# Scan layer of a four-layer network: the PSUM banks of the spread B, the products and the decays, and the steps of GpSimd

## The chip, the cores and the metric

One NeuronCore of a Trainium2 chip. The metric is the device time of one execution in microseconds, from the first to the last instruction with what little lies around it. The text calls the engines TensorE (PE in the profile, its weight loads PEld), VectorE (DVE), ScalarE (ACT), GpSimd (POOL) and SyncE (SP).

## What is computed

Four layers follow each other on an input of 2 x 64 x 64 x 256 in float32: attention, a convolution with Fourier units, a selective scan in four directions, and a whitening by groups. The change is in the third. Cut to what matters:

```python
proj = x @ W_in.T; hs, gate = split(proj)              # 4*2 sequences of 4096, I = 512
hs = silu(causal_conv4(hs) + conv_b)
dt_r, Bm, Cm = split(hs @ W_x.T)                       # N = 16 states
dt = softplus(dt_r @ W_dt.T + b_dt); A = -exp(A_log)
def step(state, inp):                                  # along the 4096 positions
    dA = exp(dt_t[:, :, None] * A)
    state = dA * state + dt_t[:, :, None] * B_t[:, None, :] * u_t[:, :, None]
    y = einsum('bin,bn->bi', state, C_t)
out = ((ys + hs * Dp) * silu(gate)) @ W_out.T
```

## The kernel before

The four layers are four blocks of instructions, one after the other. The function `mamba` is the scan layer. It takes the 8 sequences in chunks of T = 512 positions, 64 chunks in all, the first and the last written out and the 62 between them in a hardware loop of two chunks per turn (`every_chunk`). The channels lie on the partitions in four blocks of 128.

A chunk has 32 steps. Step k is one state n = k % 16 for two channel blocks (q = k // 16 picks the pair). For each of the two blocks j a step needs four things of 128 x 512:

- the decay exp(dt * A), by ScalarE (`decay`, L1185, into SBUF tile da, three steps ahead, AHEAD = 3);
- B of that state on all partitions, times dt*u (tile du). TensorE spreads B over the partitions with one matmul (`spread`, L1033, into p_b, two PSUM banks, two steps ahead, SPREAD_AHEAD = 2), and VectorE multiplies (`times_b`, L1283, into p_x, two PSUM banks, one for each j);
- the scan along the 512 positions, by VectorE (`scan`, L1301), into the ring h of four, from a start value `carry`;
- the product with C of that state (`times_c`, L1351, GpSimd, both j in one instruction of 128 x 1024), whose C comes from DRAM by a broadcasting DMA of SyncE; TensorE turns it and adds it onto y in PSUM (`add_y`, L1052, eight transposing matmuls, three steps late, Y_LAG = 3).

For eight of the 32 steps, POOLED = (2, 4, 6, 8, 10, 15, 17, 19), the work is shared out otherwise. GpSimd makes the product with B (L1342, three steps ahead, BU_AHEAD = 3, into one of two SBUF slots bu; B comes by a DMA of SyncE, issued one step ahead of the step), there is no spread, and ScalarE writes the decays into the free p_x (`decay_to_psum`, L1173). VectorE's scan then reads the decay from PSUM and the product from SBUF (L1294). The 24 other steps are called owned.

The order of each engine is written out by step k, and engines meet by counting semaphores:

- TensorE, body k: spread(k+2), add_y(k-3), then at most one piece of the next chunk's other matrix products (`piece`, L1021, L978). Pieces alternate between the two banks of p_w, which ScalarE empties in its body k+1. The list PIECES gives them: input projection at 0 to 3, convolution at 4 to 11, gated y at 12 and 13, XP (the projection to dt, B and C) at 14 and 15, output projection OUT0 at 16 and 17 and OUT1 at 18, dt at 19 to 22, gated y at 23 and 24, gate at 25 to 28. Steps 29 to 31 have none. At steps 18 and 19 a small matmul subtracts rounded parts of B. At steps 3 and 19, add_y opens with eight pairs of matmuls with a diagonal (L1047), after VectorE has read the y of the sixteen steps before (`read_y`, L1309, called READ).
- ScalarE, body k: decay_to_psum(k) if the step is pooled, carry_on(k-1) (L1191: the last state of the chunk becomes the start value of the next, after the scan of step k-1), emptying of the piece that ended in body k-1, decay(k+3), and at step 12 the silu of u and of the gate (each 128 x 2048, with a table load before them and one behind), at step 24 the logarithm of the softplus (likewise).
- VectorE, body k: READ at 3 and 19, times_b(k), scan(k).
- GpSimd, body k: times_c(k), the product for step k+3 if that is pooled, and at steps 25 to 31 one of the eight dt and du products for the next chunk (two at 31).
- SyncE, body k: the load of C for step k, once times_c of step k-4 has run, the load of B for k+1 if that is pooled.

p_x[j] is free for step k once scan j of step k-1 has run (s_scan). p_b's bank is free for owned step number i once both products of owned step i-2 have run (s_bu). XP waits for silu(u) and for ScalarE's copy out of its bank, which ScalarE issues behind both silus:

```python
if k + SPREAD_AHEAD < STEPS:
    spread(c, p, k + SPREAD_AHEAD)
elif not last:
    spread(c + 1, 1 - p, k + SPREAD_AHEAD - STEPS)
if k >= Y_LAG:
    add_y(c, p, k - Y_LAG)
```

Of the kernel before, what the change touches and what calls it, by code (L numbers as in the profile page):

```python
# [18 lines left out]
ALU = mybir.AluOpType  # L19
# [729 lines left out]
def mamba(nc, xn, w_inT, conv_w, conv_b, w_xT, split, w_dtT, b_dt, a_log, d_skip, w_outT, ident, pick, keep, bc, out):  # L749
# [31 lines left out]
    POOLED = (2, 4, 6, 8, 10, 15, 17, 19)  # L781
    OWNED = STEPS - len(POOLED)
    BU_AHEAD = 3
# [6 lines left out]

    SPLIT_AT = (18, 19)
# [3 lines left out]
    SPREAD_AHEAD = 2  # L795
# [23 lines left out]
    with ExitStack() as ctx:  # L819
# [23 lines left out]
        p_b, p_x = m.ps("b", [P, 2, T]), m.ps("x", [P, 2, T])  # L843
# [25 lines left out]
        def every_chunk(eng, body):  # L869
# [5 lines left out]
            body(NC - 1, 1, NC // 2 - 1, False, True)  # L875

# [77 lines left out]
        def _(pe):  # L954
# [70 lines left out]
            def spread(c, p, k):  # L1025
                if k in POOLED:
                    return
                i = owned(0, k)
                n = k % NS
                if k == 0:  # L1030
                    pe.wait_ge(s_parts, c + 1)
                pe.wait_ge(s_bu, c * (2 * OWNED) + (i * 2 + 2))
                nc.tensor.matmul(p_b[:, i % 2, :], pick_sb[:, n, :], parts[:, p, :], start=True, stop=True).then_inc(s_bb, 1)  # L1033
# [61 lines left out]
        def _(act):  # L1095
# [71 lines left out]
            def decay_to_psum(c, p, k):  # L1167

                K = c * STEPS + k
                for j in range(2):  # L1170
                    cb = 2 * (k // NS) + j
                    act.wait_ge(s_scan, K * 2 + (j + 1))
                    nc.scalar.activation(p_x[:, j, :], dt[:, p, cb, :], ACT.Exp,  # L1173
                                         scale=a_sb[:, cb * NS + k % NS:cb * NS + k % NS + 1]).then_inc(s_dx, 1)

            def decay(c, p, k):
                if k in POOLED:
                    return
                K = c * STEPS + k
                if k % NS == 0:  # L1180
                    act.wait_ge(s_dt, c * IB + (2 if k == 0 else 4))
                at_least(act, s_scan, K * 2 + -4)
# [25 lines left out]
            def body(c, p, half, first, last):  # L1208
                nc.scalar.copy(keep_now[:, 1 - p:2 - p], keep_sb[:, bass.ds(c + 1, 1)]).then_inc(s_keep, 1)
                act.wait_ge(s_keep, c + 1)  # L1210
                for k in range(STEPS):
                    if k in POOLED:
                        decay_to_psum(c, p, k)
                    if k >= CARRY_LAG:
                        carry_on(c, p, k - CARRY_LAG)
                    elif not first:
                        carry_on(c + -1, 1 - p, STEPS + k - CARRY_LAG)
                    if k == 0 and not last:
# [36 lines left out]
        def _(dve):  # L1255
# [12 lines left out]
            dve.sem_inc(s_bu, 4)  # L1268
# [4 lines left out]
            def times_b(c, p, k):  # L1273
                if k in POOLED:
                    return
                K = c * STEPS + k
                if k % NS == 0:
                    dve.wait_ge(s_du, c * IB + (2 if k == 0 else 4))
                q = k // NS
                dve.wait_ge(s_bb, owned(c, k) + 1)  # L1280
                for j in range(2):
                    dve.wait_ge(s_scan, K * 2 + (j + 1))
                    nc.vector.tensor_tensor(p_x[:, j, :], du[:, p, 2 * q + j, :], p_b[:, owned(0, k) % 2, :], ALU.mult).then_inc(s_bu, 1)  # L1283

            def scan(c, p, k):
# [3 lines left out]
                if k in POOLED:  # L1289
                    i = pooled(0, k)  # L1290
                    dve.wait_ge(s_bp, pooled(c, k) + 1)
                    for j in range(2):
                        dve.wait_ge(s_dx, c * (2 * len(POOLED)) + (i * 2 + j + 1))
                        nc.vector.tensor_tensor_scan(h[:, k % 4, j, :], p_x[:, j, :], bu[:, i % 2, j, :], carry[:, p, k, j:j + 1],  # L1294
# [619 lines left out]
```

## Time and profile before

| | |
|---|---|
| median of three runs | 9733.18 us (9725.85 to 9735.13) |
| the profiled execution | 9732.94 us |
| its span, first to last instruction | 9730.9 us |
| TensorE matmul busy | 8660.8 us (89%) |
| VectorE busy | 7602.7 us (78%) |
| GpSimd busy | 6833.2 us (70%) |
| ScalarE busy | 5680.4 us (58%) |
| mean granted TensorE clock | 0.903 of 2.4 GHz |

Shares of the span are averages over four layers with different limits, so they don't say what bounds the scan layer. That layer runs from about 2100 to 9252 us of the span, where the page's slices show VectorE and GpSimd at nine tenths or more. A timeline row of n instructions gives the time from the first start to the last end; VectorE's and ScalarE's instructions overlap their neighbour's end by about 0.1 us, so the cost of one is taken from start to start.

### The profile page before, as it was taken

The page shows a single profiled execution, that of the slowest core. Times are in us where ns is not written, and L with a number is a line of the kernel's source. Part 1 is how long each engine was busy: PE and PEld are TensorE (multiplying, and loading weights), DVE is VectorE, ACT ScalarE, POOL GpSimd, SP SyncE. Part 2 cuts the span into 40 slices and gives each one's busy share as a digit, 9 for nine tenths or more (in the row PEclk, how much of TensorE's full clock was granted, in tenths as well). Part 3 has the DMA queues.
Part 4 walks back from the last instruction along what each step waited for, and adds up shares of the span by engine and source line. Part 5 has one row for each costly group of instructions (what it writes and reads, how often), then busy time and mean ns, then how long its engine had stood idle before and what let it go on. Part 6 is the DMA issues. An engine that isn't in the chain of part 4 may idle for free. (4 is left out here: it accounts for less than half of the span.)

```text
span 9730.9 us, 147107 instructions
## 1 busy us (share of the span) xinstructions
PE 8660.8 (89%) x39146; PEld 5459.7 (56%) x39250; DVE 7602.7 (78%) x8838; ACT 5680.4 (58%) x10464; POOL 6833.2 (70%) x3380
## 2 busy tenths in 40 slices
PE   8999998978988998888898989888889889988778
PEld 2774676645555555555555555555555555555557
DVE  7005201249999999999999999999999999999955
ACT  1222122346667776667676676766667766677653
POOL 0000000139999999999999999999999999999941
PEclk9999999988899888989888898888988988898899
DMA  0000001433333333333333333333333333333342
GB/s 25 13 13 26 9 13 46 139 97 104 105 105 107 105 103 104 107 105 105 105 102 105 106 106 104 105 103 106 105 107 104 104 104 107 105 105 106 96 145 69
DMA packets 582831, 884.33 MB, mean 91 GB/s; under 512 B 57204, under 2 KB 242520, under 8 KB 580968
## 3 DMA queue, kind: packets, MB, share of 16 engines
q1 hardware_dynamic: 582039, 874.93, 29.0%
q8 instruction: 356, 5.83, 0.2%
q14 instruction: 436, 3.56, 0.1%
HBM read 778.24 MB, written 96.47 MB: 90 GB/s over the span
## 5 line engine op out<-in xcount | busy, mean ns | idle before, releaser
L1351 POOL TENSOR_TENSOR mm_hc<-mm_h,mm_c 128x1024 f32<-128x1024 f32 x2048 | 4808.6, 2364 | 543.1 <-DVE mm_h L1301 505.6
L1301 DVE TENSOR_TENSOR_SCAN mm_h<-mm_da,mm_carry,mm_p_x 128x512 f32<-128x512 f32 x3072 | 3755.1, 1264 | 0.0
L1052 PE MATMUL mm_p_y<-mm_ident,mm_hc 128*128 128x128 f32 x16384 | 2514.4, 304 | 120.9 <-POOL mm_hc L1351 69.2
L1052 PEld LDWEIGHTS mm_p_y<-mm_ident,mm_hc 128*128 128x128 f32 x16384 | 2064.2, 156 | 707.7 <-issue 566.0
L1283 DVE TENSOR_TENSOR mm_p_x<-mm_du,mm_p_b 128x512 f32<-128x512 f32 x3072 | 1947.2, 679 | 137.0 <-issue 69.9
L1185 ACT ACTIVATE mm_da<-mm_dt,mm_a 128x512 f32<-128x512 f32 x3072 | 2043.5, 715 | 12.6 <-POOL mm_dt L1332 2.6
L1294 DVE TENSOR_TENSOR_SCAN mm_h<-mm_p_x,mm_carry,mm_bu 128x512 f32<-128x512 f32 x1024 | 1253.0, 1265 | 261.8 <-POOL mm_bu L1342 149.7
L1342 POOL TENSOR_TENSOR mm_bu<-mm_du,mm_b 128x1024 f32<-128x1024 f32 x512 | 1210.7, 2365 | 2.1 <-DMA mm_b<-bc 1.8
L1173 ACT ACTIVATE mm_p_x<-mm_dt,mm_a 128x512 f32<-128x512 f32 x1024 | 703.3, 691 | 801.8 <-DVE mm_h L1301 801.8
L1033 PE MATMUL mm_p_b<-mm_parts,mm_pick 48*128 48x512 bf16 x1536 | 658.8, 429 | 493.4 <-DVE mm_p_x L1283 492.1
L1191 ACT ACTIVATE mm_carry<-mm_h,mm_keep_now 128x2 f32<-128x2 f32 x2047 | 590.3, 288 | 762.5 <-DVE mm_h L1301 607.6
L1033 PEld LDWEIGHTS mm_p_b<-mm_parts,mm_pick 48*128 48x128 bf16 x1536 | 144.4, 94 | 1572.6 <-DVE mm_p_x L1283 997.9
L1021 PE MATMUL mm_p_w<-mm_hs,mm_taps 128*128 128x512 f32 x2048 | 1014.9, 620 | 0.0
L234 PE MATMUL at_p_all<-at_v,at_probs 128*128 128x257 f32 x4096 | 931.1, 381 | 11.9 <-DVEq L305 11.9
L354 POOL COPY at_qnow<-at_qa 128x512 bf16 x16 | 9.8, 611 | 1254.5 <-PE at_p_all L220 658.3
L297 DVE RECIPROCAL at_recip<-at_p_all 128x4 f32<-128x4 f32 x16 | 2.9, 183 | 1106.8 <-PE at_p_all L234 1106.8
L234 PEld LDWEIGHTS at_p_all<-at_v,at_probs 128*128 128x128 f32 x4096 | 777.4, 190 | 152.3 <-ACT at_probs L342 19.6
L342 ACT ACTIVATE at_probs<-at_p_all 128x1024 f32<-128x1024 f32 x256 | 260.7, 1024 | 864.9 <-PE at_p_all L220 864.9
L1021 PE MATMUL mm_p_w<-mm_xn,mm_w_in 128*128 128x512 f32 x1024 | 540.2, 655 | 27.2 <-DVE mm_carry L1266 27.0
L1021 PE MATMUL mm_p_w<-mm_w_out,mm_yg 128*128 128x256 f32 x2016 | 478.6, 385 | 44.0 <-ACT mm_rest L1116 43.2
L1021 PEld LDWEIGHTS mm_p_w<-mm_hs,mm_taps 128*128 128x128 f32 x2048 | 366.5, 199 | 268.9 <-issue 268.9
L1021 PE MATMUL mm_p_w<-mm_w_in,mm_xn 128*128 128x512 f32 x1024 | 488.1, 600 | 1.7
(232 smaller groups left out, 9600.7 us busy)
## 6 DMA issues: line engine op xcount, KB each, us to landing
mm_c<-bc SPq DMA_DIRECT2D x2048, 256.0 KB, 3.2
mm_b<-bc SPq DMA_DIRECT2D x512, 256.0 KB, 3.5
xn<-fc_xn SPq DMA_DIRECT2D x256, 128.0 KB, 2.1
mm_xn<-xn SPq DMA_DIRECT2D x64, 512.0 KB, 4.5
mix<-mm_out SPq DMA_DIRECT2D x128, 256.0 KB, 3.4
co_xo<-mix SPq DMA_DIRECT2D x128, 256.0 KB, 2.8
at_xT<-in_xT SPq DMA_DIRECT2D x4, 2048.0 KB, 10.5
at_xnow<-in_x SPq DMA_DIRECT2D x16, 512.0 KB, 4.5
```

The costliest lines, as they stand in the source:

```text
L234: mm = nc.tensor.matmul(ps[:, 4 + g, 0:C + 1], probs[:, j % 2, r, g * P:(g + 1) * P], v_sb[:, jb, :], start=(jb == 0), stop=(jb == TILES - 1))
L1021: mm = nc.tensor.matmul(o, a, b, start=start, stop=stop)
L1033: nc.tensor.matmul(p_b[:, i % 2, :], pick_sb[:, n, :], parts[:, p, :], start=True, stop=True).then_inc(s_bb, 1)
L1052: mm = nc.tensor.matmul(y_block(tb, j), hc[:, k % HB, j, tb * P:(tb + 1) * P], ident_sb[:, :], is_transpose=True, start=False, stop=(k % N ...
L1173: nc.scalar.activation(p_x[:, j, :], dt[:, p, cb, :], ACT.Exp, scale=a_sb[:, cb * NS + k % NS:cb * NS + k % NS + 1]).then_inc(s_dx, 1)
L1185: nc.scalar.activation(da[:, k % 4, j, :], dt[:, p, cb, :], ACT.Exp, scale=a_sb[:, cb * NS + k % NS:cb * NS + k % NS + 1]).then_inc(s_da, 1)
L1191: nc.scalar.activation(carry[:, 1 - p, k, :], h[:, k % 4, :, T - 1], ACT.Copy, scale=keep_now[:, 1 - p:2 - p]).then_inc(s_carry, 1)
L1283: nc.vector.tensor_tensor(p_x[:, j, :], du[:, p, 2 * q + j, :], p_b[:, owned(0, k) % 2, :], ALU.mult).then_inc(s_bu, 1)
L1294: nc.vector.tensor_tensor_scan(h[:, k % 4, j, :], p_x[:, j, :], bu[:, i % 2, j, :], carry[:, p, k, j:j + 1], ALU.mult, ALU.add).then_inc(s ...
L1301: nc.vector.tensor_tensor_scan(h[:, k % 4, j, :], da[:, k % 4, j, :], p_x[:, j, :], carry[:, p, k, j:j + 1], ALU.mult, ALU.add).then_inc(s ...
L1342: nc.gpsimd.tensor_tensor(bu[:, i % 2, :, :], du[:, p, 2 * q:2 * q + 2, :], b_sb[:, i % BRING:i % BRING + 1, :].broadcast_to([P, 2, T]), A ...
L1351: nc.gpsimd.tensor_tensor(hc[:, k % HB, :, :], h[:, k % 4, :, :], c_sb[:, k % CRING:k % CRING + 1, :].broadcast_to([P, 2, T]), ALU.mult).t ...
```

## The change

Three edits that belong together:

1. The pooled steps are 3, 5, 8, 10, 12, 18, 21 and 24 instead of 2, 4, 6, 8, 10, 15, 17 and 19. The loads of B, GpSimd's products and the missing spreads move with them.
2. p_b and p_x, two banks each, become one ring p_q of four. Each use takes the next bank: a pooled step uses two (decay 0, decay 1), an owned step three (spread, product 0, product 1). That makes 24 x 3 + 8 x 2 = 88 uses a chunk, a multiple of four, so the banks repeat from chunk to chunk. A use waits for the last reader of the use four before it (`wait_slot`): for the products if that was a spread, for scan j if it was a product or a decay.
3. The order: spread is issued one step ahead (SPREAD_AHEAD = 1) instead of two, and decay_to_psum for step k+1 stands in ScalarE's body k, behind carry_on(k-1), instead of at the head of body k+1.

```diff
--- before.py
+++ after.py
@@ -778,8 +778,10 @@
                                   + [(GATE0 + i, (25 + i, 1)) for i in range(TB)])}
     PROLOGUE = [g for g in PIECES if g not in OLD and g not in OWN]
     CRING, BRING = 4, 2
-    POOLED = (2, 4, 6, 8, 10, 15, 17, 19)
+    POOLED = (3, 5, 8, 10, 12, 18, 21, 24)
     OWNED = STEPS - len(POOLED)
+    SLOTS = 4
+    USES = [(k, role) for k in range(STEPS) for role in ((0, 1) if k in POOLED else ("spread", 0, 1))]
     BU_AHEAD = 3
 
     def pooled(c, k):
@@ -787,12 +789,21 @@
 
     def owned(c, k):
         return c * OWNED + (k - sum(i < k for i in POOLED))
+
+    def slot(p, k, role):
+
+        return (p * len(USES) + USES.index((k, role))) % SLOTS
+
+    def used_last_by(k, role):
+
+        at = USES.index((k, role)) - SLOTS
+        return (0 if at >= 0 else -1,) + USES[at]
 
     SPLIT_AT = (18, 19)
     SILU_AT, LN_AT, READ_AT = 12, 24, 3
     DT_STEPS = (25, 26, 27, 28, 29, 30, 31, 31)
     AHEAD, CARRY_LAG = 3, 1
-    SPREAD_AHEAD = 2
+    SPREAD_AHEAD = 1
     HB, Y_LAG = 4, 3
 
     def count(c, g):
@@ -840,7 +851,7 @@
         c_sb, h, hc = m.sb("c", [P, CRING, T]), m.sb("h", [P, 4, 2, T]), m.sb("hc", [P, HB, 2, T])
         carry = m.sb("carry", [P, 2, STEPS, 2])
         yg, out_sb = m.sb("yg", [P, IB, T]), m.sb("out", [P, 2, 2, C])
-        p_b, p_x = m.ps("b", [P, 2, T]), m.ps("x", [P, 2, T])
+        p_q = m.ps("q", [P, SLOTS, T])
         p_y, p_w = m.ps("y", [P, 2, T]), m.ps("w", [P, 2, T])
 
         s_w, s_a, s_taps = m.sem("weights"), m.sem("a"), m.sem("taps")
@@ -873,6 +884,17 @@
                 body(i * 2 + 1, 1, i, False, False)
                 body(i * 2 + 2, 0, i + 1, False, False)
             body(NC - 1, 1, NC // 2 - 1, False, True)
+
+        def wait_slot(eng, c, k, role):
+
+            back, k0, role0 = used_last_by(k, role)
+            if back and isinstance(c, int) and c == 0:
+                return
+            c0 = c + back
+            if role0 == "spread":
+                eng.wait_ge(s_bu, c0 * (2 * OWNED) + (owned(0, k0) * 2 + 2))
+            else:
+                eng.wait_ge(s_scan, c0 * (2 * STEPS) + (k0 * 2 + role0 + 3))
 
         def at_least(eng, sem, v):
 
@@ -1025,12 +1047,11 @@
             def spread(c, p, k):
                 if k in POOLED:
                     return
-                i = owned(0, k)
                 n = k % NS
                 if k == 0:
                     pe.wait_ge(s_parts, c + 1)
-                pe.wait_ge(s_bu, c * (2 * OWNED) + (i * 2 + 2))
-                nc.tensor.matmul(p_b[:, i % 2, :], pick_sb[:, n, :], parts[:, p, :], start=True, stop=True).then_inc(s_bb, 1)
+                wait_slot(pe, c, k, "spread")
+                nc.tensor.matmul(p_q[:, slot(p, k, "spread"), :], pick_sb[:, n, :], parts[:, p, :], start=True, stop=True).then_inc(s_bb, 1)
 
             def y_block(tb, j):
                 at = (tb % 2) * 2 * P + j * P
@@ -1166,19 +1187,18 @@
 
             def decay_to_psum(c, p, k):
 
-                K = c * STEPS + k
                 for j in range(2):
                     cb = 2 * (k // NS) + j
-                    act.wait_ge(s_scan, K * 2 + (j + 1))
-                    nc.scalar.activation(p_x[:, j, :], dt[:, p, cb, :], ACT.Exp,
+                    wait_slot(act, c, k, j)
+                    nc.scalar.activation(p_q[:, slot(p, k, j), :], dt[:, p, cb, :], ACT.Exp,
                                          scale=a_sb[:, cb * NS + k % NS:cb * NS + k % NS + 1]).then_inc(s_dx, 1)
 
             def decay(c, p, k):
-                if k in POOLED:
-                    return
                 K = c * STEPS + k
                 if k % NS == 0:
                     act.wait_ge(s_dt, c * IB + (2 if k == 0 else 4))
+                if k in POOLED:
+                    return
                 at_least(act, s_scan, K * 2 + -4)
                 for j in range(2):
                     cb = 2 * (k // NS) + j
@@ -1209,12 +1229,12 @@
                 nc.scalar.copy(keep_now[:, 1 - p:2 - p], keep_sb[:, bass.ds(c + 1, 1)]).then_inc(s_keep, 1)
                 act.wait_ge(s_keep, c + 1)
                 for k in range(STEPS):
-                    if k in POOLED:
-                        decay_to_psum(c, p, k)
                     if k >= CARRY_LAG:
                         carry_on(c, p, k - CARRY_LAG)
                     elif not first:
                         carry_on(c + -1, 1 - p, STEPS + k - CARRY_LAG)
+                    if k + 1 in POOLED:
+                        decay_to_psum(c, p, k + 1)
                     if k == 0 and not last:
                         tail(c, 1 - p)
                     for at, g, i, n in issue_order(first, last):
@@ -1265,22 +1285,21 @@
             nc.vector.memset(hs[:, :, 0:TAPS - 1], 0.0).then_inc(s_taps, 1)
             nc.vector.memset(carry[:, 0, :, :], 0.0).then_inc(s_taps, 1)
             dve.wait_ge(s_taps, IB * TAPS + 5 + IB)
-            dve.sem_inc(s_bu, 4)
             dve.sem_inc(s_scan, 2)
             dve.sem_inc(s_yev, 1)
             dve.sem_inc(s_carry, STEPS)
 
             def times_b(c, p, k):
+                if k % NS == 0:
+                    dve.wait_ge(s_du, c * IB + (2 if k == 0 else 4))
                 if k in POOLED:
                     return
-                K = c * STEPS + k
-                if k % NS == 0:
-                    dve.wait_ge(s_du, c * IB + (2 if k == 0 else 4))
                 q = k // NS
                 dve.wait_ge(s_bb, owned(c, k) + 1)
                 for j in range(2):
-                    dve.wait_ge(s_scan, K * 2 + (j + 1))
-                    nc.vector.tensor_tensor(p_x[:, j, :], du[:, p, 2 * q + j, :], p_b[:, owned(0, k) % 2, :], ALU.mult).then_inc(s_bu, 1)
+                    wait_slot(dve, c, k, j)
+                    nc.vector.tensor_tensor(p_q[:, slot(p, k, j), :], du[:, p, 2 * q + j, :], p_q[:, slot(p, k, "spread"), :],
+                                            ALU.mult).then_inc(s_bu, 1)
 
             def scan(c, p, k):
                 K = c * STEPS + k
@@ -1291,14 +1310,14 @@
                     dve.wait_ge(s_bp, pooled(c, k) + 1)
                     for j in range(2):
                         dve.wait_ge(s_dx, c * (2 * len(POOLED)) + (i * 2 + j + 1))
-                        nc.vector.tensor_tensor_scan(h[:, k % 4, j, :], p_x[:, j, :], bu[:, i % 2, j, :], carry[:, p, k, j:j + 1],
+                        nc.vector.tensor_tensor_scan(h[:, k % 4, j, :], p_q[:, slot(p, k, j), :], bu[:, i % 2, j, :], carry[:, p, k, j:j + 1],
                                                      ALU.mult, ALU.add).then_inc(s_scan, 1)
                     return
                 i = owned(0, k)
                 for j in range(2):
-                    dve.wait_ge(s_bu, c * (2 * OWNED) + (i * 2 + j + 5))
+                    dve.wait_ge(s_bu, c * (2 * OWNED) + (i * 2 + j + 1))
                     dve.wait_ge(s_da, c * (2 * OWNED) + (i * 2 + j + 1))
-                    nc.vector.tensor_tensor_scan(h[:, k % 4, j, :], da[:, k % 4, j, :], p_x[:, j, :], carry[:, p, k, j:j + 1],
+                    nc.vector.tensor_tensor_scan(h[:, k % 4, j, :], da[:, k % 4, j, :], p_q[:, slot(p, k, j), :], carry[:, p, k, j:j + 1],
                                                  ALU.mult, ALU.add).then_inc(s_scan, 1)
 
             def read_y(c, p, q):
```

## Rows read from the trace of the kernel before

**Rows 1.** Windows: us, busy per engine (PE PEld DVE ACT POOL), clock, DMA share, GB/s.
```profile
2100.00:9200.00 7100.00, 6286.81 (x27985) 3816.39 (x27986) 6766.52 (x7244) 4946.44 (x8821) 6547.90 (x3055) 0.89 0.34 105
...
5057.00:5077.00 20.00, 20.00 (x108) 14.45 (x107) 19.11 (x20) 14.32 (x28) 17.61 (x8) 0.98 0.30 93
...
5078.00:5092.00 14.00, 14.00 (x38) 7.07 (x37) 14.00 (x16) 11.03 (x22) 9.27 (x5) 0.51 0.40 119
...
5092.00:5106.00 14.00, 14.00 (x65) 7.75 (x64) 14.00 (x17) 13.94 (x23) 12.60 (x8) 1.00 0.25 69
```
**Rows 2.** The page's costliest groups: line, counts, busy, mean, idle before and releaser.
```profile
L1294 DVE TENSOR_TENSOR_SCAN mm_h<-mm_p_x,mm_carry,mm_bu 128x512 f32<-128x512 f32 x1024 | 1253.0, 1265 | 261.8 <-POOL mm_bu L1342 149.7
```
**Rows 3.** Waits: engine and line, waited for, total us, times, longest.
```profile
DVE mm_h L1294 <- ACT mm_p_x L1173: 104.9, 66, 3.3
...
PE mm_p_w L1021 <- ACT mm_parts L1136: 36.3, 64, 0.8
```
**Rows 4.** Timeline of VectorE: start us, us, instructions [idle before <-releaser].
```profile
5003.14 1.27 DVE L1283 TENSOR_TENSOR mm_p_x<-mm_du,mm_p_b 128x512 f32<-128x512 f32 x2
...
5010.21 2.44 DVE L1294 TENSOR_TENSOR_SCAN mm_h<-mm_p_x,mm_carry,mm_bu 128x512 f32<-128x512 f32 x2
...
5012.56 1.20 DVE L1309 TENSOR_TENSOR mm_gate<-mm_gate,mm_p_y 128x1024 f32<-128x1024 f32 x1
...
5018.25 2.46 DVE L1294 TENSOR_TENSOR_SCAN mm_h<-mm_p_x,mm_carry,mm_bu 128x512 f32<-128x512 f32 x2 [0.94 <-POOL mm_bu L1342]
...
5045.01 1.26 DVE L1283 TENSOR_TENSOR mm_p_x<-mm_du,mm_p_b 128x512 f32<-128x512 f32 x2
...
5057.90 2.46 DVE L1294 TENSOR_TENSOR_SCAN mm_h<-mm_p_x,mm_carry,mm_bu 128x512 f32<-128x512 f32 x2 [2.19 <-ACT mm_p_x L1173]
...
5117.92 1.29 DVE L1283 TENSOR_TENSOR mm_p_x<-mm_du,mm_p_b 128x512 f32<-128x512 f32 x2 [2.19 <-issue]
```
**Rows 5.** Timeline of GpSimd in the same two chunks.
```profile
5003.86 2.41 POOL L1351 TENSOR_TENSOR mm_hc<-mm_h,mm_c 128x1024 f32<-128x1024 f32 x1
...
5011.13 4.69 POOL L1351 TENSOR_TENSOR mm_hc<-mm_h,mm_c 128x1024 f32<-128x1024 f32 x2
...
5116.26 2.35 POOL L1351 TENSOR_TENSOR mm_hc<-mm_h,mm_c 128x1024 f32<-128x1024 f32 x1
```
**Rows 6.** Timeline of ScalarE around step 12 of the first chunk.
```profile
5048.31 1.28 ACT L1152 ACT_TABLE_LOAD   x1
...
5049.60 1.91 ACT L1152 ACTIVATE mm_u<-mm_u 128x2048 f32<-128x2048 f32 x1
...
5051.42 1.90 ACT L1156 ACTIVATE mm_gate<-mm_gate 128x2048 f32<-128x2048 f32 x1
...
5053.41 0.56 ACT L1127 COPY mm_yg<-mm_p_w 128x512 f32<-128x512 f32 x1
```
**Rows 7.** Timeline of TensorE's matmuls in both chunks.
```profile
5054.10 3.50 PE L1021 MATMUL mm_p_w<-mm_u,mm_w_x 128*112 128x512 f32 x4 [2.09 <-ACT mm_yg L1127]
...
5179.63 3.72 PE L1021 MATMUL mm_p_w<-mm_w_out,mm_yg 128*128 128x256 f32 x16
...
5183.60 2.05 PE L1047 MATMUL mm_p_y<-mm_diag_d,mm_u 128*128 128x128 f32 x16
...
5195.27 0.60 PE L1033 MATMUL mm_p_b<-mm_parts,mm_pick 48*128 48x512 bf16 x1
...
5197.70 2.07 PE L1021 MATMUL mm_p_w<-mm_rest,mm_w_dt 16*128 16x512 f32 x2
...
5199.70 0.60 PE L1033 MATMUL mm_p_b<-mm_parts,mm_pick 48*128 48x512 bf16 x1
...
5208.54 0.39 PE L1033 MATMUL mm_p_b<-mm_parts,mm_pick 48*128 48x512 bf16 x1
...
5209.78 1.88 PE L1021 MATMUL mm_p_w<-mm_w_in,mm_xn 128*128 128x512 f32 x4
...
5211.60 0.39 PE L1033 MATMUL mm_p_b<-mm_parts,mm_pick 48*128 48x512 bf16 x1
```

## The prediction

> **What bounds the kernel now.** I read the windows first. In the scan layer's stretch VectorE (DVE) is busy 6766.52 us of 7100, TensorE 6286.81, GpSimd 6547.90, at a mean granted clock of 0.89 of 2.4 GHz [rows 1]. VectorE is therefore the bound there, and what it waits for is what can be won. The page's group for the scans of pooled steps shows 261.8 us of idle time ahead of L1294, 149.7 of it for GpSimd's product at L1342 [rows 2]; the waits give 104.9 us to ScalarE's decay in PSUM [rows 3]. Over 64 chunks that is 4.1 us per chunk.
>
> VectorE's timeline shows where they lie [rows 4]. A step of its own (two products, two scans) takes (5010.21 - 5003.14)/2 = 3.53 us, a pooled one 5012.56 - 5010.21 = 2.35, the gating of y (READ) 1.20. Waits: 0.94 before the pooled scan of step 4, with like ones at 6, 8 and 10; 2.19 before step 15; and 2.19 at the loop's turn, once in two chunks, which no edit touches. A chunk so costs 24 x 3.53 + 8 x 2.35 + 2 x 1.20 = 105.9 us of work, 4.1 of waits and 1.1 of the turn, 111.1.
>
> The first kind comes from GpSimd. Two steps, one pooled, cost VectorE 3.53 + 2.35 = 5.9 us, but GpSimd three operations of 4.69/2 = 2.35 each, 7.0 us. GpSimd also enters a chunk late: its last times_c starts 0.7 us after VectorE's step 0, then come the product for step 2 and a dt and a du piece, so that its times_c for step 0 starts at 5011.13, 8.0 us after step 0 began [rows 5]. In the other chunk of the pair VectorE's loop turn hands back 2.4 us of that (5116.26 against a step 0 at 5117.92). The second kind is ScalarE's: at step 12 it loads a table and does two silus (5048.31 to 5053.2) and then has to load the table of the exponentials again [rows 6], and the decay in PSUM of step 15 is queued behind it.
>
> **The change, part by part.** *Steps 3, 5, 8, 10, 12, 18, 21, 24.* The counts stay 24 and 8, so every engine issues the same instructions, SyncE the same loads; the b loads move with their steps, and their slots are released by the same GpSimd products. No busy time is added or removed. GpSimd in the chunk of the bad kind, from VectorE's step 0 at time 0: last times_c 0.7 to 3.0, dt and du to 5.6, times_c(0) to 8.0, the product for step 3 to 10.3, then 2.35 each: product for 5 at 17.2, for 8 at 26.5, for 10 at 33.4, for 12 at 40.4. VectorE wants them at 11.7 (after READ), 17.6, 27.1, 33.0 and 39.4 + that wait. Only steps 10 and 12 wait, 0.4 to 0.5 and 0.6 to 1.1 us: 1.3 together. In the other chunk GpSimd is 2.4 us further on and nothing waits. Left over: 32 x 1.3 = 42 us. Later pairs (18, 21, 24) are three steps apart: 9.4 us of VectorE against four times 2.35 = 9.4 of GpSimd, and GpSimd enters them idle.
>
> *Decays one step ahead.* A pooled step's decays now follow the carry of two steps earlier. The first wants the scan of step k-2, the second the products of step k-1: it is done about 1.9 us after VectorE began step k-1, 1.6 before it is wanted. What waits behind it on ScalarE is the emptying of p_w, and that has a whole step. No pooled step stands at 13 to 17, so step 12's silus delay no decay in PSUM; the decays of 13 to 15 in SBUF are ready before them and cover 2.35 + 3 x 3.53 = 12.9 us. The wait of 104.9 us goes, at a cost of nothing while that cover holds; without it, it would be the 2.19 of now.
>
> *The ring of four banks.* Use for use: spread(k+1) takes the bank that scan j=1 of step k-1 read last (behind a pooled step, scan 0 of the step before it). On VectorE the new waits are for its own earlier instructions, and cost nothing. On TensorE they do not. Before, TensorE's body k opens with spread(k+2), freed by the products of step k: almost six us before its use. After, it opens with spread(k+1), freed when VectorE's step k starts: it has 3.53 us, and ahead of it in the queue are add_y and the piece of body k-1. What TensorE may be late falls from two steps to about 2.5 to 3 us. Behind it wait VectorE's products directly.
>
> TensorE's bodies [rows 7]: at full clock 5211.60 - 5208.54 = 3.06 us with a spread (0.39), 2.7 without; spread and add_y together are 5209.78 - 5208.54 = 1.24, the piece 1.82. At half clock 5199.70 - 5195.27 = 4.43 with, 3.9 without. Full clock fits under both patterns (triple 8.8 of 9.4, pair 5.8 of 5.9). Half clock fits nowhere. And the clock falls each chunk in the dt pieces: 0.51 in 14 us, although TensorE was busy 20.00 us of the 20 before [rows 1].
>
> Walk from VectorE's step 12 at 0. ScalarE: carry, emptying, decay(15), table, silu of u, silu of gate, carry, copy of yg takes 0.2 + 0.6 + 1.3 + 1.3 + 1.8 + 1.8 + 0.2 + 0.5 = 7.7 to 8.2, by when the XP piece may start (the copy's bank is its own); now it starts at 5054.10, 9.1 after step 12's 5045.01. It takes 1.8 or, at half clock, 3.5 [rows 7]: body 15 so starts at 9.8 or, at half clock, 11.5, and spread(16) is done by 10.2 to 12.1, wanted at 12.9. Body 15 ends at 12.7 (14.4 in the half-clock case); body 16, whose spread waits for step 15's scan at 12.9 and whose OUT0 waits for ScalarE's copy of XP, at 16.0 (17.5); body 17 at 18.7 (20.2); body 18 with the first subtraction (one small matmul, as a spread) and OUT1 of 3.72 at 24.1 (25.5); body 19 with the diagonal of 2.05 and the first dt piece (half of its 2.07 at half clock) at 28.7 (30.1). All spreads up to here come before they are wanted. VectorE in the meantime goes through steps 16, 17 (3.53), 18 (2.35), READ, 19, 20 and 21 (2.35): its step 22 starts at 33.0, 23 at 36.5, 25 at 42.4. TensorE, with dt1's wait for ScalarE (36.3/64 = 0.6, [rows 3]) and half clock from there, has spread(22) at 32.3 to 33.3, spread(23) at 36.6 to 37.8, spread(25) at 43.9 to 45.0. VectorE waits 0 to 0.3, 0.1 to 0.9, 1.0 to 1.4: between 1.0 and 2.6 us, I take 1.8. After it the gate pieces run at full clock (1.00, [rows 1]) and TensorE gains 0.5 us a step. Steps 0 to 8 of the next chunk: step 0's body is at half clock and ends at about 5.7; spread(6) comes 0.4 us before it is wanted. I count nothing there. Price: 64 x 1.8 = 115 us.
>
> The kept bounds for TensorE's new wait: 0 (it stays at full clock) and 4.7 us per chunk (XP starts at 9.1 as now and takes 3.5, everything later shifted by it). I take 1.8 since the walk uses the new chain of ScalarE. A gain from it is excluded, as VectorE waits for no spread now.
>
> *Sum.* The profiled execution took 9732.94 us (0.24 under the median of the three): 9732.9 - 262 + 42 + 115 = **9628 us**.
>
> **The rivals.** *A, TensorE never holds VectorE:* 9732.9 - 262 + 42 = 9513. For it: full bodies fit, and TensorE has less idle time in front of step 12. Against it: the clock fell after 20 busy us of 20. By the Trainium skill, TensorE: Matmul & The Clock Gate, Part 1, "What's actually happening", the throttled state is the default and activity releases it, so denser work would keep the high clock; this case's 0.51 after the busy stretch does not agree. By that rule alone the time would be A's.
>
> *B, slower:* the one step of lead is too little where ScalarE lets XP start late. If XP starts at 9.1 after step 12 and at half clock, spread(16) has no slack, the READ of y waits 0.4 for add_y(15), and spreads 22, 23, 25 cost 1.9, 0.9 and 1.5: 4.7 per chunk, 9732.9 - 220 + 301 = 9814. It decides from 3.7 us per chunk up (64 x 3.7 = 237 > 220 + 17). For it: XP's row of now. Against: ScalarE then waited for TensorE's late convolution piece (its table load is at 5048.31, 3.3 after step 12), which the change brings forward.
>
> *C, a draw:* TensorE costs 3.1 to 3.7 per chunk, by a half clock that also holds in steps 0 to 8, where the slack is 0.4: 9711 to 9750.
>
> *D, the new steps don't spread GpSimd's load as the list says:* the waits move to 10 and 12 in both kinds of chunk, 64 x 1.6: 9628 + 60 = 9688; this lies in my range and on the same side.
>
> **Chances.** Forecast with D 0.47 (9570 to 9700), A 0.21, C 0.12, B 0.20. Faster by over 0.2% (19 us, about what a measurement of this kernel can tell from no change): 0.67; within: 0.12; slower 0.21. The range 9505 to 9770 takes in A, the forecast, C and the near edge of B.
>
> **What would show it.** Right: no wait of L1294 for L1173, a wait for L1342 of at most 60 us in all, at steps 10 and 12; new waits of L1283 for the spread (L1033), in the dt pieces, of about 115 us; GpSimd's and ScalarE's busy times unchanged; a chunk of VectorE about 109.5 us against 111.1. Wrong: waits of L1283 for the spread at steps 4 to 9 or above 240 us in all, a clock in the stretch under 0.86, or none at all with a clock of 1.00 in the dt pieces.

## The result and the profile after

The changed kernel takes 9578.11 us in the median of four runs (9575.37 to 9582.26), the kernel before 9729.51 (9725.75 to 9735.13): a ratio of 0.9844, 95% interval 0.9827 to 0.9861. The profiled executions differ by 9732.94 - 9582.26 = 150.7 us. Forecast were 105 us, 9628, in a range of 9505 to 9770.

The page's group of the products in the kernel before:

```profile
L1283 DVE TENSOR_TENSOR mm_p_x<-mm_du,mm_p_b 128x512 f32<-128x512 f32 x3072 | 1947.2, 679 | 137.0 <-issue 69.9
```

The page's rows of the changed kernel that answer to it and to [rows 2], with the products (L1301), the pooled scans (L1313) and the decays in PSUM (L1193, before L1173); then, from the waits, the two that matter:

```profile
PE 8676.1 (91%) x39250; PEld 5469.0 (57%) x39250; DVE 7599.4 (79%) x8838; ACT 5654.4 (59%) x10464; POOL 6837.9 (71%) x3380
...
L1301 DVE TENSOR_TENSOR mm_p_q<-mm_du,mm_p_q 128x512 f32<-128x512 f32 x3072 | 1951.5, 681 | 211.0 <-PE mm_p_q L1054 130.5
...
L1313 DVE TENSOR_TENSOR_SCAN mm_h<-mm_p_q,mm_carry,mm_bu 128x512 f32<-128x512 f32 x1024 | 1249.0, 1261 | 38.9 <-POOL mm_bu L1361 33.4
...
L1193 ACT ACTIVATE mm_p_q<-mm_dt,mm_a 128x512 f32<-128x512 f32 x1024 | 688.7, 683 | 91.9 <-DVE mm_p_q L1301 85.3
```

```profile
DVE mm_p_q L1301 <- PE mm_p_q L1054: 130.5, 137, 1.8
...
PE mm_p_w L1043 <- ACT mm_parts L1157: 56.3, 64, 0.9
```

No engine's busy time moved by more than 0.5%: VectorE has 7599 us for 7603. The 261.8 us of idle time ahead of the pooled scans are 38.9, and the wait for ScalarE's decay is gone. In its place the products wait for the spread, which they never did before. Of their 211.0 us, 64.2 are the start of the layer (67.1 of the 137.0 before) and 47.9 the loop's turn (69.9 before); the rest, 98.9, are waits for the spread. The 130.5 us of the waits' row are more than that because at 20 of the 30 turns the spread is named as well, with 32.2 us; these count as the turn here, since the turn takes no longer there than where nothing is named (1.6 us each).

To see at which step a wait lies, I summed the gaps of VectorE's timeline by step over all 64 chunks (gaps over 0.05 us; the first wait of the layer is left out). T is a product, P a pooled scan, R the READ of y, "turn" the first product after the hardware loop's branch:

```text
          turn  P4    P6    P8    P10   P12   P15    T6    T22   T23   T25  last R   sum
before    69.9  22.2  32.4  43.9  61.1   -    101.9   -     -     -     -     4.5   336
after     47.9   -     -     -     4.5  33.8   -     6.8   11.9  13.1  67.0   4.5   190
```

The chunk of the bad kind waits at steps 10 and 12 for GpSimd, the other nearly not at all (3.5 of the 38.3 us). The spread waits sit at 22, 23 and 25: 92.0 us. The layer runs from 2101.2 to 9103.0 us, 109.4 us a chunk, and before from 2101.7 to 9252.7, 111.7. The dt stretch of one chunk shows how the wait at 25 comes about. TensorE, then ScalarE, then VectorE, each as start us, us, instructions and [idle before <-releaser]:

```profile
5124.87 1.09 PE L1073 MATMUL mm_p_y<-mm_ident,mm_hc 128*128 128x128 f32 x8
5126.84 1.09 PE L1043 MATMUL mm_p_w<-mm_rest,mm_w_dt 16*128 16x512 f32 x2 [0.88 <-ACT mm_parts L1157]
5127.87 0.39 PE L1054 MATMUL mm_p_q<-mm_parts,mm_pick 48*128 48x512 bf16 x1
...
5129.28 2.07 PE L1043 MATMUL mm_p_w<-mm_rest,mm_w_dt 16*128 16x512 f32 x2
5131.28 0.60 PE L1054 MATMUL mm_p_q<-mm_parts,mm_pick 48*128 48x512 bf16 x1
...
5138.47 0.60 PE L1054 MATMUL mm_p_q<-mm_parts,mm_pick 48*128 48x512 bf16 x1
```

```profile
5122.78 1.46 ACT L1193 ACTIVATE mm_p_q<-mm_dt,mm_a 128x512 f32<-128x512 f32 x2
5124.98 0.69 ACT L1143 ACTIVATE mm_dt<-mm_p_w,mm_bdt 128x512 f32<-128x512 f32 x1 [0.74 <-PE mm_p_w L1043]
5125.56 0.68 ACT L1144 ACTIVATE mm_sp_e<-mm_p_w,mm_bdt 128x512 f32<-128x512 f32 x1
5126.13 0.57 ACT L1157 CAST mm_parts<-mm_p_w 48x512 bf16<-48x512 f32 x1
```

```profile
5122.25 1.26 DVE L1301 TENSOR_TENSOR mm_p_q<-mm_du,mm_p_q 128x512 f32<-128x512 f32 x2
...
5128.38 1.29 DVE L1301 TENSOR_TENSOR mm_p_q<-mm_du,mm_p_q 128x512 f32<-128x512 f32 x2 [0.17 <-PE mm_p_q L1054]
...
5139.20 1.29 DVE L1301 TENSOR_TENSOR mm_p_q<-mm_du,mm_p_q 128x512 f32<-128x512 f32 x2 [1.28 <-PE mm_p_q L1054]
```

Step 20 starts at 5122.25. ScalarE writes step 21's decays, stands 0.74 us until TensorE has ended the first dt piece, empties that piece with two activations, and only then copies parts (the bf16 parts of B that the spread reads) out of the bank of p_w that the second dt piece takes next. So that piece waits for the copy: 5126.84, 4.6 us into the step. Over chunks 2 to 61 that start is 4.35 us into the step in the mean. In the kernel before it is 4.61, so the piece is no later than it was; what is new is that the spreads behind it are due one step sooner. The next body is at half clock. spread(22) is done at 5128.3, spread(25) at 5139.07, and each holds VectorE.

### The profile page after: what moved, and what is told of

Its sections match the earlier page's. It is cut to its first block and busy times, and to the rows that moved or that the text cites. A ratio compares the mean times of both kernels' runs of the same rounds, so it can differ in the third digit from the quotient of the medians.

```text
span 9580.2 us, 147209 instructions
## 1 busy us (share of the span) xinstructions
PE 8676.1 (91%) x39250; PEld 5469.0 (57%) x39250; DVE 7599.4 (79%) x8838; ACT 5654.4 (59%) x10464; POOL 6837.9 (71%) x3380
## 5 line engine op out<-in xcount | busy, mean ns | idle before, releaser
L1320 DVE TENSOR_TENSOR_SCAN mm_h<-mm_da,mm_carry,mm_p_q 128x512 f32<-128x512 f32 x3072 | 3755.5, 1264 | 0.0
L1073 PE MATMUL mm_p_y<-mm_ident,mm_hc 128*128 128x128 f32 x16384 | 2547.7, 306 | 5.1 <-POOL mm_hc L1370 5.1
L1301 DVE TENSOR_TENSOR mm_p_q<-mm_du,mm_p_q 128x512 f32<-128x512 f32 x3072 | 1951.5, 681 | 211.0 <-PE mm_p_q L1054 130.5
L1313 DVE TENSOR_TENSOR_SCAN mm_h<-mm_p_q,mm_carry,mm_bu 128x512 f32<-128x512 f32 x1024 | 1249.0, 1261 | 38.9 <-POOL mm_bu L1361 33.4
L1054 PE MATMUL mm_p_q<-mm_parts,mm_pick 48*128 48x512 bf16 x1536 | 661.5, 431 | 553.3 <-DVE mm_h L1320 464.0
L1054 PEld LDWEIGHTS mm_p_q<-mm_parts,mm_pick 48*128 48x128 bf16 x1536 | 144.4, 94 | 1536.6 <-DVE mm_h L1320 995.2
L1043 PE MATMUL mm_p_w<-mm_hs,mm_taps 128*128 128x512 f32 x2048 | 963.0, 593 | 0.0
L234 PE MATMUL at_p_all<-at_v,at_probs 128*128 128x257 f32 x4096 | 931.7, 381 | 11.9 <-DVEq L305 11.9
L1193 ACT ACTIVATE mm_p_q<-mm_dt,mm_a 128x512 f32<-128x512 f32 x1024 | 688.7, 683 | 91.9 <-DVE mm_p_q L1301 85.3
L1043 PE MATMUL mm_p_w<-mm_xn,mm_w_in 128*128 128x512 f32 x1024 | 562.6, 679 | 26.9 <-DVE mm_carry L1286 26.8
```

The lines of the kernel that those rows point to most:

```text
L234: mm = nc.tensor.matmul(ps[:, 4 + g, 0:C + 1], probs[:, j % 2, r, g * P:(g + 1) * P], v_sb[:, jb, :], start=(jb == 0), stop=(jb == TILES - 1))
L1043: mm = nc.tensor.matmul(o, a, b, start=start, stop=stop)
L1054: nc.tensor.matmul(p_q[:, slot(p, k, "spread"), :], pick_sb[:, n, :], parts[:, p, :], start=True, stop=True).then_inc(s_bb, 1)
L1073: mm = nc.tensor.matmul(y_block(tb, j), hc[:, k % HB, j, tb * P:(tb + 1) * P], ident_sb[:, :], is_transpose=True, start=False, stop=(k % N ...
L1193: nc.scalar.activation(p_q[:, slot(p, k, j), :], dt[:, p, cb, :], ACT.Exp, scale=a_sb[:, cb * NS + k % NS:cb * NS + k % NS + 1]).then_inc( ...
L1301: nc.vector.tensor_tensor(p_q[:, slot(p, k, j), :], du[:, p, 2 * q + j, :], p_q[:, slot(p, k, "spread"), :], ALU.mult).then_inc(s_bu, 1)
```

## The experiments

All are of the whole network, each timed against the kernel before on the same chip. "Ratio" is to that kernel, with its 95% interval.

### The new steps alone, and the ring alone

Steps alone, on the kernel before:

```diff
-    POOLED = (2, 4, 6, 8, 10, 15, 17, 19)
+    POOLED = (3, 5, 8, 10, 12, 18, 21, 24)
```

> Only the eight steps of GpSimd are new; the banks (2 + 2), the spread two steps ahead and the decays at the head of their own body are those of the kernel before. If the order of the decays did not matter, the waits for GpSimd shrink to 35 to 45 us (step 12 above all), that for ScalarE at step 15 is gone, no product waits for a spread, and the time is 9730 - 262 + 40 = about 9510. My theory: in the dt stretch ScalarE's body k starts only when it has emptied TensorE's late dt piece (in the trace of before 2.6 us after VectorE's step 21 and 4 us after step 24 begin), so decays at the head of bodies 21 and 24 come late: VectorE waits there for L1173, 2 to 5 us a chunk, and the time is 9640 to 9830.

9768.84 us, ratio 1.0040 (1.0028 to 1.0052): 39 us slower than the 9729.54 of the kernel before, not 220 faster. The group of the pooled scans:

```profile
L1294 DVE TENSOR_TENSOR_SCAN mm_h<-mm_p_x,mm_carry,mm_bu 128x512 f32<-128x512 f32 x1024 | 1253.6, 1266 | 287.8 <-ACT mm_p_x L1173 281.4 <-ACT mm_carry L1191 1.9 <-POOL mm_bu L1342 0.6
```

By step: 159.5 us at step 21, 38.7 at 24, and 82.5 at step 5, which I had not expected. GpSimd's waits are gone, and ScalarE's decays take their place, as the theory had it. READ waits 14 us at steps 3 and 19, which it did not before.

Ring and order alone, on the changed kernel:

```diff
-    POOLED = (3, 5, 8, 10, 12, 18, 21, 24)
+    POOLED = (2, 4, 6, 8, 10, 15, 17, 19)
```

> The ring of four, the spread one step ahead and the decays one step ahead, with GpSimd's steps of before (2 to 19). My theory: the waits for GpSimd at steps 4 to 10 stay at about 130 to 150 us, the wait at step 15 shrinks by less than half of its 105, and waits for the spread of 60 to 110 us come on top: 9730 to 9830. The rival, that the ring and the order bring the gain by themselves, gives 9650 or less.

9793.86 us, ratio 1.0064 (1.0042 to 1.0085). By step: 127 us for GpSimd at 4 to 10; nothing is left of the wait at 15, where I expected more than half of it to stay; 144 us of products for the spread, at 18 and 20 to 24; 25 us of READ at 3 and 19. More spread waits than the 60 to 110 of the theory, none at 15: the time is inside the expectation. Neither half of the change is a gain. Apart they cost 0.4% and 0.6%, together they give 1.6%. The ring and the spread's shorter lead were not tried apart.

### The decays back in their own body

```diff
-                    if k + 1 in POOLED:
-                        decay_to_psum(c, p, k + 1)
+                    if k in POOLED:
+                        decay_to_psum(c, p, k)
```

> The changed kernel, but a pooled step's decays stand at the head of ScalarE's own body k again, not one body earlier. My theory: ScalarE's late bodies in the dt stretch hold them, VectorE waits for L1193 at steps 21 and 24, 1 to 4 us a chunk together: 9640 to 9830. If the order of the decays is worth nothing: 9578 within 15.

9810.89 us, ratio 1.0081 (1.0052 to 1.0109), 2.4% of the time over the changed kernel. The group of the pooled scans:

```profile
L1313 DVE TENSOR_TENSOR_SCAN mm_h<-mm_p_q,mm_carry,mm_bu 128x512 f32<-128x512 f32 x1024 | 1253.3, 1265 | 357.5 <-ACT mm_p_q L1193 351.8 <-POOL mm_bu L1361 2.6
```

159.3 us at step 21, 104.0 at 24, 88.5 at 5. One chunk of it, ScalarE and VectorE:

```profile
5106.97 0.69 ACT L1143 ACTIVATE mm_dt<-mm_p_w,mm_bdt 128x512 f32<-128x512 f32 x1 [2.09 <-PE mm_p_w L1043]
...
5109.82 1.29 ACT L1193 ACTIVATE mm_p_q<-mm_dt,mm_a 128x512 f32<-128x512 f32 x2
```

```profile
5110.54 2.46 DVE L1313 TENSOR_TENSOR_SCAN mm_h<-mm_p_q,mm_carry,mm_bu 128x512 f32<-128x512 f32 x2 [2.70 <-ACT mm_p_q L1193]
```

ScalarE first waits 2.09 us for TensorE's dt piece, and step 21's decays stand behind it. So it is the earlier decays, for which the ring makes room, that turn the new steps from a loss into a gain: this one edit is worth 9811 - 9578 = 233 us.

The run shows one thing more. TensorE's wait for ScalarE's copy of parts is the same as in the changed kernel, although no decays stand ahead of the copy here, and shorter in the ring alone, where step 21 is not pooled. From the waits of this run, then of the ring alone:

```profile
PE mm_p_w L1043 <- ACT mm_parts L1157: 56.3, 64, 0.9
```

```profile
PE mm_p_w L1043 <- ACT mm_parts L1157: 36.2, 64, 0.8
```

The kernel before has 36.3 [rows 3]. So the early decays of step 21 don't delay the copy. The 0.3 us more per chunk go with step 21 being pooled under the one-step lead: TensorE's body 20 then has no spread (0.39 us) to fill the wait with.

### What makes TensorE late in the dt stretch

The gated pieces moved from bodies 23 and 24 to 29 and 30 (with their group numbers behind those of the gate):

```diff
-   ... [(YT0, (23, 1)), (YT0 + 1, (24, 1))] + [(GATE0 + i, (25 + i, 1)) for i in range(TB)]
+   ... [(GATE0 + i, (25 + i, 1)) for i in range(TB)] + [(YT0, (29, 1)), (YT0 + 1, (30, 1))]
```

> The changed kernel with the two pieces of gated y moved from TensorE's bodies 23 and 24 (half clock, full queue) to bodies 29 and 30, which had no piece. My theory (TensorE's queue in the dt stretch is what holds VectorE at steps 22, 23 and 25, 92 us together): the piece of body 23, about 1 us at half clock, no longer stands ahead of spread(25), so the wait at step 25 (67 us) falls to under 15 and the time to 9510 to 9535. If the wait at 25 comes from something else, the time stays at 9578 within 15.

9549.85 us, ratio 0.9814 (0.9784 to 0.9843), 28 us off the changed kernel, where 43 to 68 were expected (the intervals of the two ratios overlap from 0.9827 to 0.9843). The wait at step 25 went from 67.0 to 18.7 us, and 22 and 23 took 26.5 where they had 25.0. The wait at 25 fell nearly as supposed, the time by less.

Then the diagonal matmuls of the second half of y, 2.05 us ahead of the dt pieces, moved to body 31:

```diff
                 if k % NS == 0:
                     pe.wait_ge(s_yev, c * 2 + (q + 1))
+                if k in (0, 28):
                 ...
```

(The flags that start y in PSUM move to the transposes of step 16.)

> The changed kernel; of the sixteen diagonal matmuls that open y of the second half (2.05 us in TensorE's body 19, ahead of the dt pieces) only the place is new: they are added in body 31, which has no piece. If TensorE's lateness in the dt stretch holds VectorE, the queue there is 1.9 us shorter: the waits for the spread at 22 and 23 (25 us) go and that at 25 (67 us) falls to about 20, time 9495 to 9520. If TensorE can't use the room because its bodies wait for VectorE's scans anyway, and the half clock alone builds up the lateness again behind step 21, the waits at 25 stay above 50 us and the time is 9550 to 9580.

> The run with the gated pieces at 29 and 30 (9550 us, 45 us of spread waits at 22, 23 and 25 left) and the diagonal in body 31 as well. Theory of the queue: the waits left go to under 10 us, time 9500 to 9515. Theory of the half clock alone: 9540 to 9550.

Both theories fall. With the diagonal late the changed kernel takes 9649.01 us, ratio 0.9912 (0.9895 to 0.9928): 71 us more, not 60 to 80 less. With the gated pieces late as well it takes 9611.99, ratio 0.9874 (0.9857 to 0.9890), 62 more than without the diagonal's move. The same stretch in the run with the diagonal late, TensorE:

```profile
5042.60 1.09 PE L1043 MATMUL mm_p_w<-mm_rest,mm_w_dt 16*128 16x512 f32 x2 [2.38 <-ACT mm_parts L1158]
5043.62 0.39 PE L1054 MATMUL mm_p_q<-mm_parts,mm_pick 48*128 48x512 bf16 x1
5043.94 1.78 PE L1074 MATMUL mm_p_y<-mm_ident,mm_hc 128*128 128x128 f32 x8
```

With the diagonal gone from there TensorE's first dt piece starts 1.8 us sooner, but ScalarE's copy of parts ends only 0.5 us sooner (3.7 for 4.2 us into step 20, in the mean): now step 21's decays do stand in its way. TensorE stood 2.38 us for the copy in this chunk, 134.4/64 = 2.10 in the mean. The second dt piece still starts 0.5 us sooner than in the changed kernel (3.84 us into step 20 for 4.35), but the third and fourth start 0.6 and 0.8 later, at a lower clock. The granted clock of the trace, averaged over each of VectorE's steps and over chunks 2 to 61, as a share of 2.4 GHz (0.50 is the lower level, 1.2 GHz):

```text
step              20    21    22    23    24    25    26
before           1.00  0.83  0.58  0.53  0.51  0.81  0.99
after            1.00  0.92  0.59  0.50  0.51  0.88  1.00
diagonal late    0.95  0.63  0.50  0.50  0.51  0.79  1.00
```

and all the spreads of the stretch came later: 21.4, 35.0 and 79.3 us of waits at 22, 23 and 25, for 11.9, 13.1 and 67.0. Work taken from an engine ahead of a wait had turned into idle time, and the clock fell a body earlier. That the idle time lowered it is not shown: a run below has the same edit without the wait for the copy, and its clock in step 21 is 0.76, still under 0.92.

The third theory moves ScalarE's copy itself:

```diff
                     ...
+                    if k - 1 == SPLIT_AT[1] and not last:
+                        part(c, 1 - p, 1)
                     if k + 1 in POOLED:
                         decay_to_psum(c, p, k + 1)
```

(and takes it from its old place, behind the emptying).

> The changed kernel, with ScalarE's copy of parts (L1157, for which TensorE's second dt piece waits) ahead of the decays of step 21 and the emptying of the first dt piece. Theory after the run with the late diagonal: not the length of TensorE's queue but this copy, 3.6 us after VectorE's step 20 begins, sets when the second dt piece starts, and the half clock behind it does the rest. Then dt1 starts about 0.9 us earlier, VectorE's waits for the spread at 22, 23 and 25 (92 us) fall to 25 to 45 us, and the time is 9510 to 9535. If the copy is not what counts, 9578 within 15.

9493.88 us, ratio 0.9754 (0.9737 to 0.9770): 84 us under the changed kernel, more than expected. The page's group of the products, then ScalarE and TensorE in one chunk, whose step 20 starts at 4981.65 and step 25 at 4996.97:

```profile
L1303 DVE TENSOR_TENSOR mm_p_q<-mm_du,mm_p_q 128x512 f32<-128x512 f32 x3072 | 1952.8, 683 | 133.0 <-POOL mm_du L1356 67.2
```

```profile
4983.08 0.58 ACT L1157 CAST mm_parts<-mm_p_w 48x512 bf16<-48x512 f32 x1 [1.01 <-PE mm_p_w L993]
4983.56 1.30 ACT L1193 ACTIVATE mm_p_q<-mm_dt,mm_a 128x512 f32<-128x512 f32 x2
4984.80 0.67 ACT L1143 ACTIVATE mm_dt<-mm_p_w,mm_bdt 128x512 f32<-128x512 f32 x1
```

```profile
4984.02 1.09 PE L1073 MATMUL mm_p_y<-mm_ident,mm_hc 128*128 128x128 f32 x8
4985.05 1.12 PE L1043 MATMUL mm_p_w<-mm_rest,mm_w_dt 16*128 16x512 f32 x2
...
4987.44 1.12 PE L1043 MATMUL mm_p_w<-mm_rest,mm_w_dt 16*128 16x512 f32 x2
...
4990.71 2.07 PE L1043 MATMUL mm_p_w<-mm_rest,mm_w_dt 16*128 16x512 f32 x2
...
4995.46 0.45 PE L1054 MATMUL mm_p_q<-mm_parts,mm_pick 48*128 48x512 bf16 x1
```

The second dt piece starts 3.4 us into step 20 instead of 4.6, without a wait (over chunks 2 to 61 it is 3.34 instead of 4.35), and the third still runs at full clock. The waits at 22, 23 and 25 are 8.7 us instead of 92.0. The windows of twelve us, changed kernel and this one (us, busy per engine, granted clock, DMA share, GB/s):

```profile
5126.00:5138.00 12.00, 11.16 (x35) 6.19 (x36) 11.75 (x12) 10.54 (x21) 11.64 (x5) 0.63 0.43 141
```

```profile
4985.00:4997.00 12.00, 12.00 (x50) 7.37 (x49) 12.00 (x14) 12.00 (x24) 11.50 (x5) 0.72 0.43 132
```

Over chunks 2 to 61 the clock of steps 21 to 24 is 0.96, 0.79, 0.71 and 0.78, for 0.92, 0.59, 0.50 and 0.51. Two things came together, the earlier start and the clock. The next two runs add the moved pieces, first the gated ones, then the diagonal too:

> The copy of parts first and the gated pieces at 29 and 30 (that run took 9550 with 45 us of spread waits at 22, 23 and 25). Theory: those waits fall to under 15 us, time 9510 to 9525. Rival: the low clock of bodies 21 to 25 starts earlier as TensorE gets through sooner, and the waits stay at 30 us or more.

> The same with the diagonal in body 31 too, which without the early copy cost 62 us (9612 against 9550) and made TensorE wait 2.4 us for parts in body 20. Theory: with the copy early that wait is gone and the diagonal's move no longer costs: spread waits at 22 to 25 under 15 us, waits at step 6 as before (32 us), time 9520 to 9545. If the loss of 62 us was not the copy's, it stays: 9570 or more.

With the gated pieces late it takes 9487.95 us (0.9747, 0.9730 to 0.9763), with 2.9 us of spread waits at 23, 25 and 27: the fastest kernel of this study, though its interval overlaps that of the copy alone. With the diagonal late too, 9493.33 (0.9754, 0.9738 to 0.9770): its loss of 62 us is gone. There the clock of steps 21 to 24 is 0.76, 0.58, 0.52 and 0.51, no higher than in the changed kernel, and VectorE waits 0.8 us in all at 23 and 25 (at step 6 of the next chunk it waits 15.8, for 6.8 in the changed kernel). Both runs are faster than expected. So a head start can be enough without the clock, but it is a larger one: with both edits the second dt piece starts 1.66 us into step 20, not 3.34. How much of the 84 us came from the earlier start and how much from the clock, these runs don't separate.

The same copy at the head of ScalarE's body 20 in the kernel before:

> The kernel before, with ScalarE's copy of parts at the head of its body 20, the one edit that gave the changed kernel 84 us. Theory: it is worth that only where the spread has one step of lead. Before, the lead is two steps and VectorE waits for no spread, so a TensorE that starts its second dt piece earlier brings nothing: 9720 to 9740. Rival: the early copy helps by something else, on ScalarE or by the clock: 9700 or less.

9704.77 us, ratio 0.9979 (0.9970 to 0.9989): 20 us, a quarter of the 84. The theory had 0 and the rival 9700 or less, so both are off. No product waits for a spread in either kernel. The gain lies elsewhere: 83.1 us of waits at step 15 for 101.9, and 15.4 at step 4 for 22.2. The traces show the path of the first, though not its beginning. The decay of step 15 is queued behind ScalarE's silus, and these wait for the last convolution piece of TensorE's body 11. Over chunks 2 to 61 the silu of u starts 4.03 us after VectorE's step 12 in the kernel before and 3.74 here, and the wait at 15 is 1.63 and 1.34 us a chunk, the same 0.29 less. The mean granted clock of steps 11 and 12 is 0.84 and 0.88. Why it is higher there when the copy comes earlier in the chunk before stays open.

### GpSimd's remaining wait, and the loop's turn

> As the run before, with GpSimd's steps 3, 5, 8, 10, 13, 18, 21, 24: 13 in the place of 12, for the 34 us that step 12 still waits for GpSimd's product. If that wait is only GpSimd's rate over steps 3 to 12, it goes: 30 us under the run before, 9470 to 9485. Rival: step 13's decays stand ahead of the silus on ScalarE and wait there for the products of step 12, the XP piece starts 1 to 2 us later and VectorE waits for spread(16): no gain, or 10 to 60 us lost.

(POOLED = (3, 5, 8, 10, 13, 18, 21, 24) on the run of 9611.99.) 9676.24 us, ratio 0.9942 (0.9925 to 0.9958), 64 us lost: the rival's, and a little more. GpSimd's wait at 13 is 12.5 us for 19.4 at 12, but products wait 32.6 us for spread(16), where that run had none, and READ at 19 and the products at 22 and 23 wait 13.5, 8.5 and 6.4 us longer. The silus are held by the decays of step 13, as ScalarE's order has it: the silu of u starts 5.14 us after step 12 in the mean, for 3.36 in the run before.

The kernel before with 3 in the place of 2:

> The kernel before with GpSimd's first step 3 instead of 2, the seven others as before. It is for the loop's turn, at which VectorE waited 70 us in 30 turns in the two runs with the old steps and 48 to 53 in the four with the new ones. If the load of B or GpSimd's product for step 2, which lie by the turn, make it longer, it falls to about 50 here. If it stays at 70, something else of the new list does it. Otherwise the time should be within 20 of the kernel before, 9720 to 9750: GpSimd still lags at 6, 8 and 10.

9700.90 us, ratio 0.9969 (0.9957 to 0.9982). The wait at the turn is 53.1 us for 69.9, as in the runs with the new steps (47.9 to 55.3; 70.4 in the ring with the old ones, 67.4 in the last run above). So the pooled step 2 lengthens VectorE's turn by about 0.6 us. By what, GpSimd's product at the turn or the load of B, was not tried apart. The time is 20 us below what I expected: step 15 waits 64.7 us for 101.9, by the path told above (silu of u 3.43 us after step 12, clock of steps 11 and 12 0.93). Steps 3 and 8 together wait 25 us more than in the kernel before, step 4 waits 12 less.

## Why the prediction was right, and where it wasn't

- *What the new steps save:* right. 262 us of waits for GpSimd and ScalarE were to become 42; they are 38.9, nearly all at the two steps named and in the kind of chunk named. The runs of the two halves and the late decays bear the working out: new steps without early decays only trade GpSimd's waits for ScalarE's.
- *The spread's single step of lead:* right in place, 115 forecast and 92.0 + 6.8 measured. The waits are at 22 (11.9), 23 (13.1) and 25 (67.0), in the order of the walk's 0 to 0.3, 0.1 to 0.9 and 1.0 to 1.4 per chunk. Step 6, counted at nothing with 0.4 us of slack, waits in 6 chunks, 1.1 us in each; a wait there was one of my signs of being wrong, and at 6.8 us in all it is a small miss.
- *Missed in the dt stretch:* "What waits behind it on ScalarE is the emptying of p_w, and that has a whole step." Behind step 21's decays also stands the copy of parts, for which TensorE's second dt piece waits, and the walk names that wait only by its size. In the changed kernel the decays cost the copy nothing: ScalarE had to wait for TensorE's first dt piece behind them in each of chunks 2 to 61 (0.49 us in the mean), and with the decays back in their own body the wait for the copy is the same 56.3 us. The size was off: I took 0.6 us from the kernel before, and it is 56.3/64 = 0.88. I put the price down to the half clock and the queue. The price was about right, but its lever was the copy's place behind the emptying, an order as old as the kernel before: moving it gave 84 us, nearly the whole price. Emptying the queue ahead of it (diagonal late) made it worse.
- *Left out:* the loop's turn. I wrote that no edit touches it, and it gave 22 us, 69.9 to 47.9; 17 of them are seen with step 3 for 2 alone. With 3 from the pooled scans, 16 from the spread and about 3 of a slightly shorter start these make 44 of the 46 us between 105 and 151.
- *The rivals.* A (9513) asked that TensorE never holds VectorE. It isn't what the change does, but the runs with the copy first come near that case: 9488 to 9494, where A's sum less the 22 us of the turn is 9491. Its rule, the Trainium skill's TensorE: Matmul & The Clock Gate, Part 1, "What's actually happening", that activity releases the throttle, agrees with these runs only in part. For it: mean waits of 2.10, 0.88 and 0 us for the copy went with a clock of 0.63, 0.92 and 0.96 in step 21 (diagonal late, changed kernel, copy first). Against it: 0.57 went with 0.83 in the kernel before, 0 with 0.76 where the diagonal is late and the copy first, and 0.51 and 0.72 stand in stretches without any idle time. B (9814) needed XP late, 9.1 us behind the start of step 12. In the changed kernel it starts 7.7 behind in the mean over chunks 2 to 61 (8.5 in the kernel before), at the lower end of the walk's 7.7 to 8.2; ScalarE's silus start 3.0 us behind step 12 for 4.0, as the argument against B had it. The chunk of these rows, from VectorE's and TensorE's timelines, is one of the latest, with 8.3:

```profile
5095.16 2.46 DVE L1313 TENSOR_TENSOR_SCAN mm_h<-mm_p_q,mm_carry,mm_bu 128x512 f32<-128x512 f32 x2
```

```profile
5103.49 2.80 PE L1043 MATMUL mm_p_w<-mm_u,mm_w_x 128*112 128x512 f32 x4 [0.17 <-ACT mm_yg L1148]
```

- C and D did not come true: spread waits of 99 us and not 200, GpSimd's in one kind of chunk.

## What to carry to other kernels

Two edits can each lose and win together: spread out by itself, a schedule meets the next queue, and an order by itself has nothing to order. Try them apart before crediting either. Where a ring shortens a producer's lead to one step, look at what the producer itself waits for, in the step where it is latest: one copy of 0.57 us on a third engine, moved ahead of an emptying that itself waited for TensorE, was worth 84 us, and 2.05 us of matmuls moved out of TensorE's queue ahead of that wait lost 71. When work is taken from an engine that then waits for something else, nothing is gained there; here TensorE's clock was lower too, by what is not shown.

## What the runs showed of the hardware

Neither TensorE's idle time nor its busy share alone told its clock. Mean waits of 0.88 and 2.10 us for the copy were followed by a mean granted clock of 0.92 and 0.63 of 2.4 GHz in the step behind them, but 0.57 by 0.83 in the kernel before, and no wait by 0.96 in one run and 0.76 in another. In 14 us in which TensorE was busy 14.00 the clock was 0.51 [rows 1]. At the turn of its hardware loop VectorE is idle for 2.3 us (69.9/30) in the kernel before and for 1.8 (53.1/30) in the one that differs from it only in GpSimd's first step, 3 for 2.
